# Attention's sums finished block by block inside the tile loop, in a graph kernel of two attention and three relation layers

### What is the reference?

```python
def transformer_conv(x, edge_index, wq, bq, wk, bk, wv, bv, ws, bs, heads, out_ch):
    q = (x @ wq + bq).reshape(n, heads, out_ch)          # 4 heads of 64
    k = (x @ wk + bk).reshape(n, heads, out_ch)
    v = (x @ wv + bv).reshape(n, heads, out_ch)
    qi, kj, vj = (q[dst], k[src], v[src])
    alpha = jnp.sum(qi * kj, axis=-1) / math.sqrt(out_ch)
    amax = segment_max(alpha, dst, num_segments=n)
    ex = jnp.exp(alpha - amax[dst])
    denom = segment_sum(ex, dst, num_segments=n)
    alpha = ex / denom[dst]
    out = segment_sum(vj * alpha[..., None], dst, num_segments=n)
    return out.reshape(n, heads * out_ch) + x @ ws + bs

def batch_norm(x, gamma, beta):
    mean = jnp.mean(x, axis=0)
    var = jnp.mean(jnp.square(x - mean), axis=0)
    return (x - mean) * jax.lax.rsqrt(var + EPS) * gamma + beta

h = leaky_relu(batch_norm(transformer_conv(x, ...1), g1, be1))
h = leaky_relu(batch_norm(transformer_conv(h, ...2), g2, be2))
x = layernorm(x + h)                                     # then the relation layers
```

### What does the change do?

The loop over pairs goes on for some steps past the last pair and is written out for all trips on DVE and PE. As soon as all edges of a block are in, DVE inverts its denominators (steps 0 and 1), divides its sums into the new tile `mean` (step 2), PE turns them in a free part of banks 6 and 7, and DVE adds them to `st` (step 4) and computes the statistics of its 128 columns (step 5). The block's place is read from `order_t` into a register. GpSimd and ScalarE no longer take part in this. The statistics are kept for 25 blocks instead of 7 groups of columns. The diff, cut:

```diff
@@ -126,9 +126,10 @@
     for trip in range(written):
         for u in range(U):
             step(trip, u)
-    with eng.Fori(written, trips) as trip:
-        for u in range(U):
-            step(trip, u)
+    if written < trips:
+        with eng.Fori(written, trips) as trip:
+            for u in range(U):
+                step(trip, u)
     for u in range(lag):
         step(trips, u)
 
...
@@ -428,6 +429,8 @@
         behind += T // 2
         xs = ht_flat[:, behind:behind + 4 * (P + 1)].rearrange("p (s e) -> p s e", e=P + 1)
         behind += 4 * (P + 1)
+        mean = ht_flat[:, behind:behind + WPT * HD].rearrange("p (w v) -> p w v", v=HD)
+        behind += WPT * HD
         assert behind <= 2 * NP
 
 
...
@@ -571,15 +574,13 @@
         NPROJ = [NT + 2 * 2 * NB + NT, 2 * NB + NT]
         NSKIP = NT
         LAG_S, LAG_WT, LAG_O, LAG_ACC = 1, 3, 4, 5
-        SKIPTRIPS = -(-(NT + LAG_ACC) // U)
+        ATTSTEPS = pairs_of_blocks(NT - 1) + LAG_ACC + 2 + 5
         LAG_SUM, LAG_RACC = 2, 3
         AT_LOAD, AT_TURN, AT_TAKE, AT_ROOT, AT_KEEP, AT_CLEAR, AT_REST, AT_STORE = -10, -6, -5, -3, -2, 4, 5, 14
         AT_OUT = (1, 3, 4)
         FIN = 5
         RS = 2
-        BYDVE, BYPOOL = (NT + 1) // 2, NT // 2
-        DVEDIV, POOLDIV = (0, 2), (1, 3, 4)
-        assert len(DVEDIV) + len(POOLDIV) == NT // DG
+        AT_DIV, TURNPAIR, AT_SUM, AT_STATS = 2, -1, 4, 5
         STEPD = NREL
 
 
...
@@ -704,21 +705,6 @@
                 for u in range(U - LAND, U):
                     landed(0, u, GT - 1)
 
-            def turned_sums(l):
-
-                def add(j):
-                    g.wait_ge(s_half, l * BYPOOL + j // 2 + 1)
-                    g.tensor_tensor(block_of(j), turned_of(j), block_of(j), ALU.add).then_inc(s_padd, 1)
-
-                g.wait_ge(event("rden"), l + 1)
-                for i in POOLDIV[0:2]:
-                    divide(g, i).then_inc(event("divided_pool"), 1)
-                for j in range(1, 6, 2):
-                    add(j)
-                divide(g, POOLDIV[2]).then_inc(event("divided_pool"), 1)
-                for j in range(7, NT, 2):
-                    add(j)
-
             g.wait_ge(s_lin, 32)
             g.wait_ge(event("starts"), 1)
             g.wait_ge(event("turned"), 2)
...
@@ -729,7 +715,7 @@
 
             for l in range(2):
                 if l:
-                    g.wait_ge(s_tr, NT)
+                    g.wait_ge(s_div, NT)
                     g.memset(acc, 0.0).then_inc(event("cleared"), 1)
                 g.wait_ge(event("tables"), l + 1)
                 if l == 0:
...
@@ -767,23 +751,17 @@
             for i in range(3):
                 eng.wait_ge(s_ho[l - 1][i], 16 * len(range((i + 2) % 3, NT, 3)))
 
-        def sums_of(j):
-
-            return bank[j % 4][:, 0:2 * P].rearrange("p (w c d) -> p c w d", c=2, d=W)
-
-        def divide(eng, i):
-
-            w = slice(i * DG * WPT, (i + 1) * DG * WPT)
-            return eng.tensor_tensor(acc[:, w, 0:HD], acc[:, w, 0:HD],
-                                     rden[:, w].unsqueeze(2).to_broadcast([P, DG * WPT, HD]), ALU.mult)
-
-        def turned_of(j):
-
-            return ht_flat[:, j // 2 * 2 * P:(j // 2 + 1) * 2 * P].rearrange("p (c w d) -> p c w d", c=2, d=W)
-
-        def block_of(j):
-
-            return st[:, :, j * P:(j + 1) * P].rearrange("p c (w d) -> p c w d", d=W)
+        def base_of(l, k):
+
+            return max(pairs_of_blocks(k) + LAG_ACC + 1, NT + LAG_ACC + 3 + 3 * k if l else 0)
+
+        def blocks_at(l, p, offset):
+
+            return [k for k in range(NT) if base_of(l, k) + offset == p]
+
+        def turned_part(l, k):
+
+            return bank[6 + (base_of(l, k) + TURNPAIR) % 2][:, 2 * P:4 * P]
 
         def window_registers(eng, stride=1):
 
...
@@ -1106,27 +1083,12 @@
                     pe.wait_ge(s_pev, sum(NPROJ))
                 attention_tiles(pe, l)
 
-                for j in range(NT):
-                    if j // DG in DVEDIV:
-                        pe.wait_ge(event("divided_dve"), l * len(DVEDIV) + DVEDIV.index(j // DG) + 1)
-                    else:
-                        pe.wait_ge(event("divided_pool"), l * len(POOLDIV) + POOLDIV.index(j // DG) + 1)
-                    if j >= 4 and j % 2 == 0:
-                        pe.wait_ge(s_add, l * BYDVE + (j - 4) // 2 + 1)
-                    if j >= 4 and j % 2:
-                        pe.wait_ge(s_half, l * BYPOOL + (j - 4) // 2 + 1)
-                    for w in range(WPT):
-                        for k in range(2):
-                            o = bank[j % 4][k * HD:(k + 1) * HD, w * 2 * W:(w + 1) * 2 * W].rearrange("p (c d) -> p c d", c=2)
-                            ins = pe.matmul(o, acc[:, WPT * j + w, 0:HD], ident_heads[:, k, :, :], start=True, stop=True)
-                    ins.then_inc(s_tr, 1)
-
 
             pe.wait_ge(event("leaky"), 2 * NB)
-            pe.wait_ge(s_add, 2 * BYDVE)
+            pe.wait_ge(s_add, 2 * NT)
             for i in range(NT):
                 if i >= 2:
-                    pe.wait_ge(s_add, 2 * BYDVE + i - 1)
+                    pe.wait_ge(s_add, 2 * NT + i - 1)
                 for c in range(2):
                     ins = pe.transpose(bank[i % 2][:, c * P:(c + 1) * P], ht[:, c, i * P:(i + 1) * P], ident[:, :])
                 ins.then_inc(s_tr, 1)
...
@@ -1221,11 +1184,22 @@
                     for k in range(2):
                         ins = pe.transpose(bank[4 + slot % 2][:, k * P:(k + 1) * P], et[:, 2 * (slot % RL) + k, 0:P], ident[:, :])
                     ins.then_inc(s_ep, 1)
+                for k in blocks_at(l, trip * U + u - LAG_O - 2, TURNPAIR):
+                    pe.wait_ge(s_add, l * NT + k + 1)
+                for k in blocks_at(l, trip * U + u - LAG_O, TURNPAIR):
+                    pe.wait_ge(s_div, l * NT + k + 1)
+                    pe.wait_ge(s_acc, 2 * (at + min(base_of(l, k) + TURNPAIR - 1, PAIRS)))
+                    part = turned_part(l, k)
+                    for w in range(WPT):
+                        for h in range(2):
+                            o = part[h * HD:(h + 1) * HD, w * 2 * W:(w + 1) * 2 * W].rearrange("p (c d) -> p c d", c=2)
+                            ins = pe.matmul(o, mean[:, w, :], ident_heads[:, h, :, :], start=True, stop=True)
+                    ins.then_inc(s_tr, 1)
                 if live(trip, u, LAG_O):
                     p, slot, r = tile_of(trip, u, LAG_O)
                     pe.wait_ge(s_es, at + p + 1)
                     wait_freed(pe, s_acc, 2 * (at + p - 1))
-                    if l and isinstance(trip, int):
+                    if l:
                         if 2 <= p < NT + 2:
                             pe.wait_ge(s_skip, 2 * (p - 1))
                         if p < NT:
...
@@ -1249,7 +1223,7 @@
                                             start=True, stop=True)
                     ins.then_inc(s_sc, 1)
 
-            run_steps(pe, LAG_O, step, written=SKIPTRIPS if l else 1)
+            run_steps(pe, ATTSTEPS - PAIRS, step, written=TRIPS)
 
         def skip_of(pe, i, part):
 
...
@@ -1362,10 +1336,6 @@
             for l in range(2):
                 attention_acts(act, l, act_windows)
 
-                for j in range(1, NT, 2):
-                    act.wait_ge(s_tr, l * NT + j + 1)
-                    act.copy(turned_of(j), sums_of(j)).then_inc(s_half, 1)
-
                 act.wait_ge(event("var"), l + 1)
                 act.activation(bn_t[:, :, 1], bn_t[:, :, 0], ACT.Sqrt).then_inc(event("std"), 1)
                 act.wait_ge(event("affine"), l + 1)
...
@@ -1602,14 +1573,6 @@
             step(v.tensor_tensor(run_tot[:, :], cend[:, :], cnt_w[:, :], ALU.subtract))
             after()
 
-
-            def block_stats(l, nb):
-                n = min(512, N - nb * 512)
-                end = min(NT, (nb + 1) * NB4)
-                v.wait_ge(s_add, l * BYDVE + (end + 1) // 2)
-                v.wait_ge(s_padd, l * BYPOOL + end // 2)
-                for c in range(2):
-                    step(v.bn_stats(stats[:, c, nb, :], st[:, c, nb * 512:nb * 512 + n]))
 
             def rows_of(trip, slot):
                 g = trip * GU + slot
...
@@ -1700,25 +1663,8 @@
                     tell("tables", v.memset(ntop[:, :], 0.0))
                     keys_of_jobs(v, step, after, tell)
                 v.wait_ge(event("cleared"), l + 2)
-                attended(v, l, dve_windows)
-
-                v.wait_ge(s_acc, (l + 1) * T)
-                step(v.tensor_scalar(rden[:, :], acc[:, :, HD], 1e-30, None, ALU.max))
-                after()
-                v.reciprocal(rden[:, :], rden[:, :]).then_inc(event("rden"), 1)
-                v.wait_ge(event("rden"), l + 1)
-                for i in DVEDIV:
-                    divide(v, i).then_inc(event("divided_dve"), 1)
-
-                for j in range(0, NT, 2):
-                    v.wait_ge(s_tr, l * NT + j + 1)
-                    if l and j == 0:
-                        v.wait_ge(s_skip, 2 * NT)
```

(75 more changed lines are left out.)

### What did one profiled run look like?

How to read it: one execution, slowest core, us unless ns; L and a number is a source line. 1 busy time by engine, 2 the same in 40 slices (tenths; PEclk the granted TensorE clock), 3 DMA queues, 4 the chain that set the end, 5 groups by cost and what they waited for, 6 DMA issues and landing times.

```text
span 3902.9 us, 117112 instructions
## 1 busy us (share of the span) xinstructions
PE 3018.5 (77%) x29094; PEld 2259.1 (58%) x29094; DVE 2874.1 (74%) x10472; ACT 1540.9 (39%) x3818; POOL 2667.5 (68%) x2835
## 2 busy tenths in 40 slices
PE   5888106777777797777775898998898988989996
PEld 3444104555555475555553777776777776777775
DVE  8999305777777677777777777776777776788887
ACT  1000004666666257666662333332333332233332
POOL 5777764777777267777765777675777675667774
PEclk8777557999999999999997999998999999999999
DMA  2222127888888268888873444443444443444443
GB/s 72 54 56 54 32 63 242 238 236 237 237 238 237 82 193 237 234 237 234 238 211 116 123 124 124 122 125 109 121 124 122 122 122 100 116 118 118 118 117 104
DMA packets 386489, 576.46 MB, mean 148 GB/s; under 512 B 134783, under 2 KB 272434, under 8 KB 386164
## 3 DMA queue, kind: packets, MB, share of 16 engines
q0 software_dynamic: 155264, 442.19, 39.6%
q1 hardware_dynamic: 176106, 123.75, 11.0%
q10 hardware_dynamic: 54794, 6.81, 1.1%
HBM read 531.36 MB, written 41.07 MB: 147 GB/s over the span
## 4 chain that ended last, share of the span: by engine, by line
PE 20%; issue 19%; POOL 15%; DMA 11%; DVE 10%; DVEq 5%; ACT 2%; POOLq 1%; ACTq 1%; SPq 0%
PE bank L1322 7%; POOL gring L688 6%; POOL ht L656 5%; DMA ht<-kv_rows,src_i 4%; DMA gring<-h_rows,gidx 4%; PE bank L1273 3%; POOL gring L656 3%; PE bank L1305 2%; DVE region L2025 2%; DMA gring<-kv_rows,src_i 2%; DVE rings L2018 2%; PE bank L1235 1%; PE bank L1214 1%; DVE ht L1960 1%; DVEq L2025 1%
## 5 line engine op out<-in xcount | busy, mean ns | idle before, releaser
L688 POOL DMA_INDIRECT gring<-h_rows,gidx x1248 | 1199.6, 961 | 492.9 <-issue 371.7
L1322 PE MATMUL bank<-ht,rings 128*128 128x96 f32 x6192 | 860.8, 284 | 174.5 <-DVE region L2025 164.8
L1322 PEld LDWEIGHTS bank<-ht,rings 128*128 128x128 f32 x6192 | 767.5, 194 | 358.9 <-issue 300.5
L1404 ACT ACTIVATE rings<-rings 128x512 f32<-128x512 f32 x774 | 487.5, 630 | 1197.8 <-DVE rings L2018 1146.7
L2018 DVE TENSOR_TENSOR rings<-bank,gring 128x256 f32<-128x256 f32 x1548 | 652.2, 422 | 368.8 <-POOLq L669 240.3
L656 POOL DMA_INDIRECT gring<-kv_rows,src_i x512 | 487.1, 951 | 236.0 <-issue 140.4
L656 POOL DMA_INDIRECT ht<-kv_rows,src_i x512 | 486.5, 950 | 160.6 <-issue 133.9
L2025 DVE TENSOR_TENSOR region<-region,bank 128x192 f32 x1548 | 545.9, 353 | 32.7 <-PE bank L1322 13.5
L1443 ACT ACTIVATE ht<-ht,ntop 128x129 f32<-128x129 f32 x1024 | 413.2, 404 | 283.8 <-DVE ntop L1960 276.6
L636 POOL DMA_INDIRECT edge_records<-rings x416 | 409.8, 985 | 155.0 <-issue 152.3
L1273 PE MATMUL bank<-nnwt,rings 64*128 64x256 f32 x3096 | 459.8, 417 | 37.6 <-DMA rings<-edge_attr_T 37.6
(11 more groups left out here) (320 smaller groups left out, 4174.5 us busy)
## 6 DMA issues: line engine op xcount, KB each, us to landing
rings<-node_in_window_T SPq DMA_DIRECT2D x256, 128.0 KB
rings<-edge_attr_T SPq DMA_DIRECT2D x1548, 16.0 KB
gring<-h_rows,gidx POOLq DMA_INDIRECT x1248
kv_rows<-rows SPq DMA_DIRECT2D x50, 258.0 KB, 2.5
ht<-h_rows SPq DMA_DIRECT2D x75, 128.0 KB
gring<-kv_rows,src_i POOLq DMA_INDIRECT x512
ht<-kv_rows,src_i POOLq DMA_INDIRECT x512
region<-edge_records SPq DMA_DIRECT2D x13, 576.0 KB, 6.9
```

Source lines behind the costliest of these rows:

```text
L688: g.indirect_dma_start(out=gring_r[:, 2 * u + k, :], out_offset=None, in_=h_d[l], in_offset=bass.IndirectOffsetOnAxis(ap=gidx_r[:, half, 2 ...
L1322: ins = pe.matmul(b[:, (2 * k + c) * SEG:(2 * k + c + 1) * SEG], prod[:, slot % RL, (2 * k + c) * P:(2 * k + c + 1) * P], one, start=True, ...
L1404: act.activation(prod[:, slot % RL, :], prod[:, slot % RL, :], ACT.Relu).then_inc(s_msg, 1)
```

### How long did it take before?

| what | value |
|---|---|
| time, median of 3 | 3921.11 us (3916.41 to 3923.66) |
| profiled execution: its time, its span | 3904.65 us, 3902.9 us |
| PE matmul busy | 3018.5 us (77%) |
| DVE busy | 2874.1 us (74%) |
| POOL (GpSimd) busy | 2667.5 us (68%) |
| ACT (ScalarE) busy | 1540.9 us (39%) |
| instructions: PE, DVE | 29094, 10472 |
| code-loading DMA queues | 127 and 198 packets, 2.08 and 1.62 MB |

### What did the forecast say?

The prediction took gathers to pace the attention loops at 2.50 us a pair, with a serial end behind each. From 3921 us, minus 32 for shorter ends, plus 8 for the ring running short, it forecast 3897 us, range 3877 to 3922.

### Faster or slower?

The edit hardly moved the run time (+0.30%).

The changed kernel took 3931.12 us (median of 20 runs) against 3919.36 us of the kernel before (median of 20 runs beside them): ratio 1.0030, 95% interval 1.0023 to 1.0036. It is slower by about 12 us; 3897 us was forecast, with 3922 us as the upper end.

What follows compares the result with a forecast made beforehand.

Steps and rivals of the forecast that it cites:

- The serial ends behind the two loops: Behind each attention layer's loop: 22.2 us of serial work, about 6 us left after the change, 32 us saved in all.
- The loop is paced by the gathers: In the loop over 256 pairs of each layer: gathers set the pace at 2.50 us a pair, DVE busy 73%.
- The added work is hidden in the slack: Inside the loop: 3 us of added work a block against 4 us of compute slack, so mostly hidden.
- the ring of eight pairs absorbs bursts: Inside the loop: the ring takes up bursts; 4 us a layer, 8 in all, charged for its running short.
- The written-out code of PE costs nothing: PE's unrolled code already fed under load: second layer's first steps had PE busy 19.58 of 20 us at 221 GB/s.
- The way to the other side: In the loops: DVE's register work and waits fill the slack, 0.1 us more a pair, 3940 us; chance of slower 0.11.

### Why was the prediction wrong?

The main cause of the measured outcome: inside the loop PE has to wait for DVE up to twice per block, for the division and for the addition, and both come at the very end of DVE's step. These waits last 109 us over the two layers, all but 7 us of it inside the loops. With the turning put one step later and the addition moved to the front of DVE's step, and all work and all code kept, they fell to under 10 us, most of it in the serial ends, and the kernel took 3902.91 us, 13.3 us less than the kernel before, where the changed kernel takes 11.8 us more. The hand-offs are thus worth 25 us, more than twice the whole loss. A second cost, 13.6 us, is that of writing out the loops of PE and DVE. Together they outweigh the 30 us that the shorter ends give.

The steps of the prediction, one by one:

1. *The serial ends behind the two loops are 22 us each, and about 6 us of each remain.* Right: 7.2 us remained, so 15.0 us went in each layer, 30 in all (32 were forecast).
2. *The loop is paced by the gathers, at 2.50 us a pair.* Right for the kernel before: its first layer took 655.6 and 656.9 us in two profiles, and from the start of its first gather to that of the last 643 and 644 us, 1.26 us each.
3. *The added work is hidden in the slack, and the ring of eight pairs absorbs bursts; 8 us in all for both layers.* This term was mis-sized; the loops grew by 25 us each in the profiles, 50 in all, and by the medians all that the change costs comes to 42 us (the 30 us of the ends plus the 11.8 us of loss), of which 28 us are not the written-out code. The volume was judged rightly: with all of DVE's added work and no hand-off to PE, the kernel took 3900.34 us and its loops 665.5 and 677.9 us, against 663.3 and 675.9 us with the loops only written out. What was left out is the order. A sum of busy times doesn't see that PE, which runs ahead of DVE, is held until DVE's step is over, and that DVE then waits for PE's next scores: one block cost PE 1.20 and 1.72 us and DVE 1.12 us between them. The ring does not absorb this, as it buffers gathered rows and the stall is between the engines behind it: the waits of POOL for PE to free the ring rose from 58.4 to 85.3 us. With DVE's division, addition and statistics cut to slivers and the hand-offs kept, PE still waited 86 us, and the kernel took 3914.99 us, 13 us less than the changed kernel when each is taken against the kernel before beside it. So the hand-offs cost most when the work stands ahead of them, and the work costs little without them.
4. *The written-out code of PE costs nothing, as PE was busy 19.58 of 20 us in a stretch of such code before.* Wrong. Writing out both loops and changing nothing else made the kernel slower by 13.6 us (3929.82 against 3916.21 us), PE's alone by 11.5, DVE's alone by 4.3. The stretch that the prediction read was one of 20 us in which PE had extra matmuls to do and the DMA engines moved 221 GB/s. Over 630 us of the first loop the code packets of PE rose from 4 to 63. Long pauses of PE (1.9 us and more) came 13 times there instead of 2 with both loops written out, but only 6 times with PE's alone, whose loops were as long.
5. *The way to the other side: register work and waits fill the slack, 51 us more over 512 pairs.* The size was near that of the profiles (50 us in the loops; 42 by the medians), the cause only in part: it was named as a volume that every pair pays, and it was two stalls per block.

The account in medians: -30.0 us by the shorter ends, +13.6 by the written-out loops, +25.1 by the hand-offs (3931.12 against 3902.91 us, each taken against the kernel before beside it), which leaves +3 for DVE's added work and the rest, and makes +11.8. About 2 of these 3 us are the longer aggregation (1.52 us a layer instead of 0.55), and the first gather starts some 4 us sooner.

On the fourth point the Trainium skill, page "Runtime: NRT & Kernel Launch", section "Instruction fetch mechanics", says that an engine's sequencer streams code in blocks of 16 KiB by its own DMA queue, that what it costs to cross from one block to the next is mostly hidden, and that kernels prefer full unrolling where possible. The packets of one queue agree in size (2.08 MB in 127 of them), those of the other are half as large (1.62 MB in 198). For this loop, in which the DMA engines move 237 GB/s at the same time, the measured 11.5 us speak against both that the cost is hidden and that unrolling is to be preferred, though no run shows the fetch itself to be what costs them.

On the clock the same skill, page "TensorE: Matmul & The Clock Gate", section "What's actually happening", says that a clock gate sets the array's clock by how busy PE has been recently, with 1.2 and 2.4 GHz as its two states. The trace agrees: after a pause of 2.67 us the granted clock was 0.50 for 5 us.

What stays open: whether a code packet delays the gathered rows that share its DMA engine or holds back PE's own sequencer, since the trace shows only that a code packet is near most long pauses of PE (69 of 88); no run took the one apart from the other, and as the number of these pauses does not follow the time, they are not shown to be where the 13.6 us go. What the lower clock costs is open too: over two stretches of 630 us, one in each loop, PE was at 0.50 for 24 us in the first profile of the kernel before, 109 in the changed one, 72 with the later hand-offs, but 92 in the kernel without turning, which was the fastest of all. Nor is it shown how the 25 us divide between the division and the addition, as both hand-offs were moved together. And whether the relation stage, whose code is unchanged, is really some microseconds slower when the attention loops of PE are written out (1853 to 1861 us in six profiles against 1841 to 1850 in three).

### What carries over to other kernels?

Before work is moved from a serial end into a pipelined loop, look for the step at which each engine hands it over, and at where in the partner's step that stands: slack in busy time pays for volume, not for a wait at the end of a step. Give a hand-off a further step of distance, or put it at the front of the partner's step; here the two together, one for the division and the other for the addition, turned 12 us of loss into 13 us of gain. And price the loop's written-out code as a change of its own, by a run that only writes it out.

### What did the runs show of the hardware?

- Code in a straight line was not free beside busy DMA: with PE's loops written out there were 63 code packets of 16 KB instead of 4 in 630 us, while the DMA engines moved 237 GB/s, and the whole kernel took 11.5 us more.
- A single pause of PE of 2.67 us was followed by 5 us at a granted clock of 0.50, in which 52 matmuls took the place of the 73 that the 8 us before (117 of them) would give in that time. By this estimate the pause costs PE more than its length. Over the first loop (640 to 1270 us) the clock was 0.99 and 0.98 in the two profiles of the kernel before and 0.96 with PE's loop written out.
- The same division, addition and statistics cost little where nobody waited for them (3 to 5 us, an estimate from the medians after the ends and the code are taken off), while cutting them down saved 13 us where a hand-off stood behind them, about 2 of it in the serial ends.
